# Attention masks of all heads in one 512-column product ahead of the scores, and no rings of node numbers and row indices

## The chip, the cores and the metric

The kernel runs on one core of a Trainium2 chip. The metric is the device time of one execution in microseconds. The median of the runs before the change is 4170.2 us (three runs, 4169.53 to 4171.05).

## What is computed

Two graph layers over 3125 nodes with 256 features and 50000 edges that are sorted by target node.

```python
# gated layer
ei   = concat(x[src], edge_attr_64)
msg  = sigmoid(ei @ Wg + bg) * (relu(ei @ W1 + b1) @ W2 + b2)
x1   = norm(x + norm(segment_sum(msg, dst) + x) * gamma + beta)
# attention layer, run twice: 4 heads of 128, then 1 head of 256; a loop edge for each node is added
m     = xl[src] + xr[dst] + edge_attr_4 @ We          # xl = x @ Wl, xr = x @ Wr
score = sum(leaky_relu(m, 0.2) * att)                 # one number per edge and head
alpha = softmax of score over the edges of one target
out   = segment_sum(alpha * xl[src], dst)             # heads side by side, or their mean
```

After each attention pass come a bias, a normalization and (between the passes) an elu; at the end a residual and a normalization.

## The kernel before, in words

Nodes lie in 26 tiles of 128. Edges are worked off in 416 steps of 128 edges; a step's edges all have their target in one node tile. A table in SBUF (`k["idx"]`, `k["dl"]`) holds for each step the rows to gather and each edge's target number within its tile. Three loops run over the 416 steps: `gated_steps`, then `attention_steps` for the first layer (4 heads, 512 columns) and again for the second (1 head, 256 columns), with projections of the nodes between them. All step loops are written out in full (`every_step`), so a step's number is a constant in each instruction.

The order of each engine's work is the order in the code; engines meet by semaphores. TensorE's body of step i of the attention loop does four things in this order: the scores of step i-2 (L1185 and L1187), the projections m of step i (transposes L1204, in the second layer products L1209, the edge part L1210), the sums of step i-4 (L1220), and the transposes of the exponentials of step i-3 (L1228). In the score block, for each head, products of the attention column (as a 128 x 128 stationary tile) with the leaky tile go into that head's 128 columns of a PSUM bank: one product for a head of the first layer, two for the head of the second. All are f32. Then one bf16 product per head adds the mask: stationary `cold` (0 where the edge belongs to the node's row, -1 elsewhere), moving `bigi`, a diagonal of 1e30. So a score of a foreign edge becomes about -1e30. The block waits for the leaky tile of its step (L1181), and its last product raises `wide_made`.

VectorE then takes the maximum (L1291), makes `cold` of its own step (L1296), the new lower bound and its drop (L1303, L1306), and the leaky tile (L1309) from m and ScalarE's slope (L1239). ScalarE stores the bound (L1243), takes the exponentials of each head (L1247) and copies the transposed exponentials (L1253), which TensorE's sums need. VectorE and ScalarE read the step's tile number from registers that are loaded eight steps at a time (class `Numbers`).

GpSimd gathers rows by indirect DMA into rings of 8 steps (L1170; in the gated loop 4 steps, L621). Ahead of every fourth step it waits for VectorE, copies the next four steps' target numbers and row indices into a two-part ring (`dl`, `ix`; L1160 and L1161, in the gated loop L613 and L614), and waits for its own copy. VectorE waits for these copies in every fourth step before it reads `dl`.

In `setup`, GpSimd makes `ident` and `bigi` (L413 to L418). `U` is 16, `IRING` 4.

Of the kernel before, what the change touches and what calls it, by code (L numbers as in the profile page):

```python
# [24 lines left out]
F32 = mybir.dt.float32  # L25
BF16 = mybir.dt.bfloat16
I32 = mybir.dt.int32

P = 128
# [14 lines left out]
IRING = 4  # L44
# [85 lines left out]
def gnn(nc, a, out):  # L130
    with ExitStack() as whole:
# [33 lines left out]
        k["low"] = sb("low", [P, NT, HEADS])  # L165
        k["den"] = sb("den", [P, NT, HEADS])
        k["ident"] = sb("ident", [P, P])
        k["bigi"] = sb("bigi", [P, P], BF16)
        k["node_row"] = sb("node_row", [P, P])
        k["part"] = sb("part", [P, 1])  # L170
        k["dl"] = sb("dl", [P, ST])
# [80 lines left out]
def setup(nc, a, k, w, sb, ps, sem):  # L252

    with ExitStack() as scope:
# [83 lines left out]
        with nc.Block() as block:  # L338
# [67 lines left out]
            @block.gpsimd  # L406
            def _(pool):
                nc.gpsimd.iota(iot_i[:], [[1, P]], base=0, channel_multiplier=0)
                nc.gpsimd.iota(par_i[:], [[0, 1]], base=0, channel_multiplier=1)
                nc.gpsimd.iota(stp_i[:], [[P, SW]], base=0, channel_multiplier=1)  # L410
                nc.gpsimd.memset(ones[:], 1.0)
                nc.gpsimd.memset(k["den"][:], 1.0)
                nc.gpsimd.memset(k["ident"][:], 0.0)  # L413
                nc.gpsimd.memset(k["bigi"][:], 0.0).then_inc(pool_own, 1)
                pool.wait_ge(pool_own, 1)
                nc.gpsimd.affine_select(out=k["ident"][:], in_=k["ident"][:], compare_op=ALU.not_equal, fill=1.0,
                                        base=0, pattern=[[-1, P]], channel_multiplier=1)
                nc.gpsimd.affine_select(out=k["bigi"][:], in_=k["bigi"][:], compare_op=ALU.not_equal, fill=BIG,  # L418
                                        base=0, pattern=[[-1, P]], channel_multiplier=1).then_inc(consts, 1)
                pool.wait_ge(rows_known, 1)  # L420
                for j in range(SW):
                    at = bass.IndirectOffsetOnAxis(ap=rcol_i[:, j:j + 1], axis=0)
                    nc.gpsimd.indirect_dma_start(out=dwin[:, j], out_offset=None, in_=a["dst"], in_offset=at).then_inc(win_in, 16)
                    nc.gpsimd.indirect_dma_start(out=swin[:, j], out_offset=None, in_=a["src"], in_offset=at).then_inc(win_in, 16)
                    nc.gpsimd.indirect_dma_start(out=ewin[:, j], out_offset=None, in_=a["ea4"], in_offset=at).then_inc(win_in, 16)
                pool.wait_ge(loaded, 16 * 8)
                for t in range(NT):
                    last = nc.gpsimd.tensor_tensor(k["xn"][:, t], k["xn"][:, t], beta[:], ALU.add)
                last.then_inc(xb, 1)
# [129 lines left out]
def gated_steps(nc, a, k, sb, ps, sem):  # L559

    RING = 4
    with ExitStack() as scope:
        ix = sb("g_ix", [P, 2, IRING, 2], I32, scope)
        dl = sb("g_dl", [P, 2, IRING], F32, scope)
        xw = sb("g_xw", [P, RING, 2 * D], F32, scope)
        eat = sb("g_eat", [P, RING, P], F32, scope)
        z = sb("g_z", [P, 2, 2 * D], F32, scope)
# [6 lines left out]
        core_ps = ps("core_ps", [P, 2, 512], scope)  # L574
        sum_ps = ps("sum_ps", [P, 2, 512], scope)

        ix_ready = sem("g_ix_ready", scope)
        xw_in = [sem(f"g_xw_in{i}", scope) for i in range(RING)]
        ea_in = [sem(f"g_ea_in{i}", scope) for i in range(RING)]
        edge_made = sem("g_edge_made", scope)  # L580
# [10 lines left out]
        with nc.Block() as block:  # L591
# [12 lines left out]
            @block.gpsimd  # L604
            def _(pool):
                nc.gpsimd.memset(eat[:], 0.0).then_inc(padded, 1)

                def body(i):
                    half = i.k // IRING % 2
                    if i.k % IRING == 0:  # L610
                        if i.back(2 * IRING).live:
                            pool.wait_ge(msg_made, i.back(IRING + 1).done)
                        nc.gpsimd.tensor_copy(dl[:, half], k["dl"][:, bass.ds(i.s, IRING)])  # L613
                        nc.gpsimd.tensor_copy(ix[:, half], k["idx"][:, bass.ds(i.s, IRING), :]).then_inc(ix_ready, 1)  # L614
                        pool.wait_ge(ix_ready, i.turns(IRING))
                        nc.gpsimd.nop(nofuse=True)
                    if i.back(RING).live:
                        pool.wait_ge(z_made, i.back(RING).done)
                        nc.gpsimd.nop(nofuse=True)
                    at = bass.IndirectOffsetOnAxis(ap=ix[:, half, i.k % IRING, 0:1], axis=0)  # L620
                    nc.gpsimd.indirect_dma_start(out=xw[:, i.slot(RING)], out_offset=None, in_=k["d_xw"],  # L621
                                                 in_offset=at).then_inc(xw_in[i.slot(RING)], 16)
                every_step(body, U, STEPS, 0)
# [48 lines left out]
            def _(dve):  # L672
# [3 lines left out]
                def body(i):  # L676
# [13 lines left out]
                        nc.vector.tensor_tensor(row, row, sum_ps[:, j.slot(2), 0:D], ALU.add).then_inc(added, 1)  # L690
                    j = i.back(2)
                    if j.live:
                        if j.k % IRING == 0:
                            dve.wait_ge(ix_ready, j.turns(IRING))
                        nc.vector.tensor_scalar(hot[:, j.slot(2)], k["node_row"][:], dl[:, j.k // IRING % 2, j.k % IRING:j.k % IRING + 1],
                                                None, ALU.is_equal)
                        dve.wait_ge(core_made, j.done)
                        dve.wait_ge(gate_made, j.done)
                        nc.vector.tensor_tensor(msg[:, j.slot(2)], core_ps[:, j.slot(2), 0:D], gate[:, j.slot(4)],
                                                ALU.mult).then_inc(msg_made, 1)  # L700
# [369 lines left out]
def attention_steps(nc, k, w, sb, ps, sem, layer, heads, ch):  # L1070
# [11 lines left out]
    ahead = layer - 1  # L1082
    n = f"t{layer}_"
    with ExitStack() as own:
        ix = sb(n + "ix", [P, 2, IRING, 2], I32, own)
        dl = sb(n + "dl", [P, 2, IRING], F32, own)
        xl = sb(n + "xl", [P, RING, W], F32, own)
        if layer == 1:
            xr = sb(n + "xr", [P, RING, W], F32, own)
# [16 lines left out]
        turn_ps = ps(n + "turn_ps", [P, 512], own)  # L1106
        sum_ps = ps(n + "sum_ps", [P, 2, 512], own)

        ix_ready = sem(n + "ix_ready", own)
        xl_in = [sem(n + f"xl_in{i}", own) for i in range(RING)]  # L1110
        xr_in = [sem(n + f"xr_in{i}", own) for i in range(RING)]
        ea_in = [sem(n + f"ea_in{i}", own) for i in range(2)]
# [18 lines left out]
        with nc.Block() as block:  # L1131
# [18 lines left out]
            @block.gpsimd  # L1150
            def _(pool):
                nc.gpsimd.memset(ea[:], 0.0).then_inc(padded, 1)

                def body(i):
                    if i.live:
                        half = i.k // IRING % 2
                        if i.k % IRING == 0:
                            if i.back(2 * IRING).live:
                                pool.wait_ge(leaky_made, i.back(IRING + 1).done)
                            nc.gpsimd.tensor_copy(dl[:, half], k["dl"][:, bass.ds(i.s, IRING)])  # L1160
                            nc.gpsimd.tensor_copy(ix[:, half], k["idx"][:, bass.ds(i.s, IRING), :]).then_inc(ix_ready, 1)  # L1161
                            pool.wait_ge(ix_ready, i.turns(IRING))
                            nc.gpsimd.nop(nofuse=True)
                        if i.back(RING).live:
                            pool.wait_ge(sum_made, i.back(RING).done)
                            nc.gpsimd.nop(nofuse=True)
                        for c, side in enumerate("lr"[:3 - layer]):
                            at = bass.IndirectOffsetOnAxis(ap=ix[:, half, i.k % IRING, c:c + 1], axis=0)
                            rows, landed = (xl, xl_in) if side == "l" else (xr, xr_in)
                            nc.gpsimd.indirect_dma_start(out=rows[:, i.slot(RING)], out_offset=None, in_=k[f"d_x{side}{layer}"],  # L1170
                                                         in_offset=at).then_inc(landed[i.slot(RING)], 16)
                every_step(body, U, STEPS, 0)

            @block.tensor
            def _(pe):
                tiles = Numbers(pe, f"{n}row", k["tile_i"], NT - 1, U)

                def body(i):
                    j = i.back(2)
                    if j.live:  # L1180
                        pe.wait_ge(leaky_made, j.done)  # L1181
                        for h in range(heads):
                            o = wide_ps[:, j.slot(2), h * P:(h + 1) * P]
                            for c in range(h * ch // P, (h + 1) * ch // P):
                                nc.tensor.matmul(o, w["att_col"][:, c:c + 1].to_broadcast((P, P)), leaky[:, j.slot(4), c * P:(c + 1) * P],  # L1185
                                                 start=(c == h * ch // P), stop=False, skip_group_check=True)
                            last = nc.tensor.matmul(o, cold[:, j.slot(4)], k["bigi"][:], start=False, stop=True,  # L1187
                                                    skip_group_check=True)
                        last.then_inc(wide_made, 1)
                    if i.live:  # L1190
                        if layer == 1:
# [65 lines left out]
            def _(dve):  # L1257
                tiles = Numbers(dve, f"{n}tile", k["tile_i"], NT - 1, U)

                def body(i):  # L1260
# [30 lines left out]
                        nc.vector.tensor_reduce(top[:, j.slot(2)], wide_ps[:, j.slot(2), 0:HP].rearrange("p (h e) -> p h e", e=P),  # L1291
                                                AX.X, ALU.max).then_inc(top_made, 1)
                    if i.live:
                        if i.k % IRING == 0:
                            dve.wait_ge(ix_ready, i.turns(IRING))
                        nc.vector.tensor_scalar(cold[:, i.slot(4)], k["node_row"][:], dl[:, i.k // IRING % 2, i.k % IRING:i.k % IRING + 1],  # L1296
                                                -1.0, ALU.is_equal, ALU.add)
                    if j.live:
                        dve.wait_ge(top_made, j.done)
# [137 lines left out]
```

## Time and profile before

| what | us |
|---|---|
| median of the runs | 4170.2 |
| the profiled execution's own time | 4168.47 |
| its span, first to last instruction | 4166.7 |
| TensorE busy (share of the span) | 3667.4 (88%) |
| VectorE busy | 3154.4 (76%) |
| ScalarE busy | 2040.7 (49%) |
| GpSimd busy | 1914.7 (46%) |

The three step loops lie at about 160 to 1210 us (gated), 1382 to 3005 us (first attention) and 3226 to 4072 us (second). The duration that a TensorE row gives is longer than the distance to the next row's start, since passes follow one another before the earlier one has drained; the distance between starts is what a pass takes from the stream.

### The profile page before, as it was taken

How to read it: one execution, taken by the hardware profiler on the slowest of the kernel's cores; microseconds unless marked ns; L12 is line 12 of the kernel's file. 1: busy time of each engine (PE TensorE's matmuls, PEld its weight loads, DVE VectorE, ACT ScalarE, POOL GpSimd, SP SyncE). 2: the span in 40 equal slices, each digit the busy share in tenths (PEclk: the TensorE clock that was granted, in tenths of full speed). 3: DMA queues.
4: the chain of work that ended last, by engine and by line, in shares of the span. 5: the costliest groups of instructions: out<-in, count | busy, mean ns of one | idle time of the engine just before them, and what ended most of it. 6: DMA issues, size and time to landing. Idle time of an engine off the chain costs nothing. (4 is left out here: it accounts for less than half of the span.)

```text
span 4166.7 us, 98438 instructions
## 1 busy us (share of the span) xinstructions
PE 3667.4 (88%) x27944; PEld 3104.6 (75%) x27944; DVE 3154.4 (76%) x10860; ACT 2040.7 (49%) x8592; POOL 1914.7 (46%) x2525
## 2 busy tenths in 40 slices
PE   5599999999958799999999999999746998999990
PEld 1366666666633699999999999999635888888880
DVE  4566666666677677777777777777776888888887
ACT  0133333333313566666666666666523555555550
POOL 0544444444433555555555555555246555555543
PEclk9799999999979999999999999999878999999995
DMA  5544444444422444444444454444300333333331
GB/s 192 141 124 116 124 116 123 117 122 118 121 52 110 140 139 141 140 140 140 140 141 140 141 141 140 140 140 140 79 18 30 105 105 105 104 107 104 106 95 35
DMA packets 242723, 486.49 MB, mean 117 GB/s; under 512 B 72622, under 2 KB 122634, under 8 KB 242224
## 3 DMA queue, kind: packets, MB, share of 16 engines
q0 software_dynamic: 120384, 383.36, 32.3%
q1 hardware_dynamic: 111110, 83.98, 6.9%
q10 hardware_dynamic: 10730, 13.14, 0.9%
q8 instruction: 234, 3.83, 0.4%
q14 instruction: 265, 2.17, 0.2%
HBM read 448.28 MB, written 32.04 MB: 115 GB/s over the span
## 5 line engine op out<-in xcount | busy, mean ns | idle before, releaser
L1170 POOL DMA_INDIRECT t_xl<-d_xl,t_ix x832 | 791.2, 951 | 1031.8 <-PE banks L1220 869.7
L1185 PE MATMUL banks<-t_leaky,att_col 128*128 128x128 f32 x4992 | 830.6, 289 | 0.0
L1220 PE MATMUL banks<-t_xl,t_exps_t 128*128 128x128 f32 (+1 forms) x4160 | 739.7, 309 | 94.8 <-ACT t_exps_t L1253 94.6
L1185 PEld LDWEIGHTS banks<-t_leaky,att_col 128*128 128x128 f32 x4992 | 722.2, 191 | 45.0
L1247 ACT ACTIVATE t_exps<-banks,t_low 128x128 f32<-128x128 f32 x2080 | 729.8, 366 | 0.2
L1239 ACT ACTIVATE t_slope<-banks 128x512 f32<-128x512 f32 (+1 forms) x832 | 410.0, 493 | 647.5 <-PE banks L1210 642.2
L1204 PE MATMUL banks<-ident,t_xl 128*128 128x128 f32 x2496 | 697.4, 279 | 28.9 <-DMA t_xr<-d_xr,t_ix 15.8
L1282 DVE SCALAR_TENSOR_TENSOR acc<-acc,t_fade,banks 128x128 f32 (+1 forms) x2080 | 662.0, 368 | 1.0 <-issue 0.3
L1309 DVE TENSOR_TENSOR t_leaky<-banks,t_slope 128x512 f32<-128x512 f32 (+1 forms) x832 | 463.1, 557 | 250.8 <-ACT t_slope L1239 249.5
L1220 PEld LDWEIGHTS banks<-t_xl,t_exps_t 128*128 128x128 f32 x4160 | 529.5, 192 | 122.7 <-ACT t_exps_t L1253 117.9
L682 DVE TENSOR_TENSOR g_z<-banks,g_xw 128x512 f32<-128x512 f32 x416 | 287.7, 692 | 348.5 <-PE banks L632 348.3
L1210 PE MATMUL banks<-t_ea,we 128*128 128x128 bf16 x2496 | 548.5, 220 | 0.0
L621 POOL DMA_INDIRECT g_xw<-d_xw,g_ix x416 | 396.2, 952 | 189.9 <-issue 95.6
L665 ACT ACTIVATE g_rt<-banks 128x256 f32<-128x256 f32 x416 | 159.4, 383 | 647.0 <-PE banks L641 647.0
L1170 POOL DMA_INDIRECT t_xr<-d_xr,t_ix x416 | 393.2, 945 | 139.6 <-issue 139.6
L1187 PE MATMUL banks<-bigi,t_cold 128*128 128x128 bf16 x2080 | 456.2, 219 | 0.0
L1291 DVE TENSOR_REDUCE t_top<-banks 128x4 f32<-128x512 f32 (+1 forms) x832 | 405.3, 487 | 65.2 <-PE banks L1187 64.6
L1204 PE MATMUL banks<-ident,t_xr 128*128 128x128 f32 x1664 | 454.7, 273 | 0.0
L632 PE MATMUL banks<-wee,g_eat 128*128 128x512 f32 x832 | 427.0, 595 | 28.0 <-DMA g_eat<-in_ea64t 28.0
L1247 ACT ACTIVATION_READ_ACCUMULATOR t_exps<-banks,t_low 128x1 f32 x2080 | 431.4, 207 | 0.0
L648 PE MATMUL banks<-w,g_rt 128*128 128x256 f32 x1664 | 428.2, 380 | 0.0
L1204 PEld LDWEIGHTS banks<-ident,t_xl 128*128 128x128 f32 x2496 | 351.3, 141 | 55.1 <-issue 16.9
(191 smaller groups left out, 6716.8 us busy)
## 6 DMA issues: line engine op xcount, KB each, us to landing
t_dlb<-d_dl SPq DMA_DIRECT2D x104, 256.0 KB
g_eat<-in_ea64t SPq DMA_DIRECT2D x416, 32.0 KB, 2.2
t_xl<-d_xl,t_ix POOLq DMA_INDIRECT x832, 3.3
t_ea<-d_ea SPq DMA_DIRECT2D x208, 36.0 KB
d_xw<-s_xws SPq DMA_DIRECT2D x26, 256.0 KB
g_xw<-d_xw,g_ix POOLq DMA_INDIRECT x416
d_xl<-acc SPq DMA_DIRECT2D x26, 256.0 KB
d_xr<-p_xr SPq DMA_DIRECT2D x26, 256.0 KB
```

What stands on the lines that cost most here:

```text
L632: nc.tensor.matmul(edge_ps[:, i.slot(2)], eat[:, i.slot(RING)], k["wee"][:], start=True, stop=True).then_inc(edge_made, 1)
L648: nc.tensor.matmul(o, rt[:, j.slot(2), c * P:(c + 1) * P], k["w2"][:, c], start=(c == 0), stop=False)
L1170: nc.gpsimd.indirect_dma_start(out=rows[:, i.slot(RING)], out_offset=None, in_=k[f"d_x{side}{layer}"], in_offset=at).then_inc(landed[i.slo ...
L1185: nc.tensor.matmul(o, w["att_col"][:, c:c + 1].to_broadcast((P, P)), leaky[:, j.slot(4), c * P:(c + 1) * P], start=(c == h * ch // P), sto ...
L1187: last = nc.tensor.matmul(o, cold[:, j.slot(4)], k["bigi"][:], start=False, stop=True, skip_group_check=True)
L1204: nc.tensor.matmul(o, rows[:, i.slot(RING), cols], k["ident"][:], is_transpose=True, start=(r == 0), stop=False, skip_group_check=True)
L1210: last = nc.tensor.matmul(o, w["we"][:, cols], ea[:, i.k // IRING % 2, i.k % IRING], start=False, stop=True, skip_group_check=True)
L1220: last = nc.tensor.matmul(sum_ps[:, j.slot(2), cols], exps_t[:, j.slot(2), h * P:(h + 1) * P], xl[:, j.slot(RING), cols], start=True, stop ...
L1239: nc.scalar.activation(slope[:, i.slot(2)], m_ps[:, i.slot(2), 0:W], ACT.Copy, scale=SLOPE).then_inc(slope_made, 1)
L1247: last = nc.scalar.activation(exps[:, j.slot(2), cols], wide_ps[:, j.slot(2), cols], ACT.Exp, bias=low[:, j.slot(2), h:h + 1], accum_out=s ...
L1282: last = nc.vector.scalar_tensor_tensor(row, row, fade[:, j.slot(4), h:h + 1], sum_ps[:, j.slot(2), cols], ALU.mult, ALU.add)
L1309: nc.vector.tensor_tensor(leaky[:, i.slot(4)], m_ps[:, i.slot(2), 0:W], slope[:, i.slot(2)], ALU.max).then_inc(leaky_made, 1)
```

## The change

The diagonal `bigi` holds four copies side by side, one per head. In the score block one product, as wide as all heads together (512 columns in the first layer, 128 in the second), writes the mask into the bank first; the products of the heads are added to it. The rings of target numbers and row indices are dropped in all three loops, with their copies and waits: the gathers and VectorE read the table directly.

```diff
-        k["bigi"] = sb("bigi", [P, P], BF16)
+        k["bigi"] = sb("bigi", [P, HEADS, P], BF16)
...
-                                        base=0, pattern=[[-1, P]], channel_multiplier=1).then_inc(consts, 1)
+                                        base=0, pattern=[[0, HEADS], [-1, P]], channel_multiplier=1).then_inc(consts, 1)
...
-                    half = i.k // IRING % 2
-                    if i.k % IRING == 0:
-                        if i.back(2 * IRING).live:
-                            pool.wait_ge(msg_made, i.back(IRING + 1).done)
-                        nc.gpsimd.tensor_copy(dl[:, half], k["dl"][:, bass.ds(i.s, IRING)])
-                        nc.gpsimd.tensor_copy(ix[:, half], k["idx"][:, bass.ds(i.s, IRING), :]).then_inc(ix_ready, 1)
-                        pool.wait_ge(ix_ready, i.turns(IRING))
-                        nc.gpsimd.nop(nofuse=True)
...
-                    at = bass.IndirectOffsetOnAxis(ap=ix[:, half, i.k % IRING, 0:1], axis=0)
+                    at = bass.IndirectOffsetOnAxis(ap=k["idx"][:, i.s, 0:1], axis=0)
...
-                        if j.k % IRING == 0:
-                            dve.wait_ge(ix_ready, j.turns(IRING))
-                        nc.vector.tensor_scalar(hot[:, j.slot(2)], k["node_row"][:], dl[:, j.k // IRING % 2, j.k % IRING:j.k % IRING + 1],
+                        nc.vector.tensor_scalar(hot[:, j.slot(2)], k["node_row"][:], k["dl"][:, j.s:j.s + 1],
...
                         pe.wait_ge(leaky_made, j.done)
+                        nc.tensor.matmul(wide_ps[:, j.slot(2), 0:HP], cold[:, j.slot(4)],
+                                         k["bigi"][:, 0:heads].rearrange("p h e -> p (h e)"), start=True, stop=False, skip_group_check=True)
                         for h in range(heads):
                             o = wide_ps[:, j.slot(2), h * P:(h + 1) * P]
                             for c in range(h * ch // P, (h + 1) * ch // P):
-                                nc.tensor.matmul(o, w["att_col"][:, c:c + 1].to_broadcast((P, P)), leaky[:, j.slot(4), c * P:(c + 1) * P],
-                                                 start=(c == h * ch // P), stop=False, skip_group_check=True)
-                            last = nc.tensor.matmul(o, cold[:, j.slot(4)], k["bigi"][:], start=False, stop=True,
-                                                    skip_group_check=True)
+                                last = nc.tensor.matmul(o, w["att_col"][:, c:c + 1].to_broadcast((P, P)), leaky[:, j.slot(4), c * P:(c + 1) * P],
+                                                        start=False, stop=(c == (h + 1) * ch // P - 1), skip_group_check=True)
                         last.then_inc(wide_made, 1)
```

The attention loops drop their ring in the same way as the gated loop (there GpSimd waited for `leaky_made`, and the tile made from the target numbers is `cold`).

## Rows read from the trace of the kernel before

**Rows 1.** Length; busy us (count) of PE, PEld, DVE, ACT, POOL; clock; DMA; GB/s.
```profile
160.00:1210.00 1050.00, 1036.85 (x4576) 714.15 (x4576) 685.33 (x1701) 333.82 (x833) 427.45 (x621) 0.99 0.43 118
1382.00:3005.00 1623.00, 1586.39 (x14976) 1535.44 (x14976) 1271.40 (x4594) 1107.64 (x4994) 818.23 (x1035) 1.00 0.48 138
3226.00:4072.00 846.00, 760.70 (x7488) 689.45 (x7488) 744.46 (x3330) 485.99 (x2497) 426.64 (x621) 0.99 0.36 104
```

**Rows 2.** TensorE timeline, first attention loop: start, duration, line, operands, count.
```profile
2403.16 1.11 PE L1220 MATMUL banks<-t_xl,t_exps_t 128*128 128x128 f32 x8
...
2404.55 0.39 PE L1185 MATMUL banks<-t_leaky,att_col 128*128 128x128 f32 x2
2404.77 0.22 PE L1187 MATMUL banks<-bigi,t_cold 128*128 128x128 bf16 x1
2404.83 0.44 PE L1185 MATMUL banks<-t_leaky,att_col 128*128 128x128 f32 x2
2405.10 0.22 PE L1187 MATMUL banks<-bigi,t_cold 128*128 128x128 bf16 x1
...
2405.77 0.22 PE L1187 MATMUL banks<-bigi,t_cold 128*128 128x128 bf16 x1
2405.82 0.28 PE L1204 MATMUL banks<-ident,t_xl 128*128 128x128 f32 x1
...
2406.94 1.11 PE L1220 MATMUL banks<-t_xl,t_exps_t 128*128 128x128 f32 x8
```

**Rows 3.** Timeline of TensorE, gated loop: bf16 of 256 columns, then f32.
```profile
601.86 0.27 PE L649 MATMUL banks<-b2s,ones 128*128 128x256 bf16 x1
601.96 0.60 PE L655 MATMUL banks<-g_msg,g_hot 128*128 128x256 f32 x2
602.40 1.02 PE L632 MATMUL banks<-wee,g_eat 128*128 128x512 f32 x2
```

**Rows 4.** Waits, 1382 to 3005 us: total us, times, longest.
```profile
POOL t_xl L1170 <- PE banks L1220: 618.7, 395, 2.7
...
PE banks L1220 <- ACT t_exps_t L1253: 21.0, 54, 1.4
```

**Rows 5.** Waits, 3226 to 4072 us.
```profile
PE banks L1220 <- ACT t_exps_t L1253: 73.6, 55, 1.7
```

**Rows 6.** Timeline of all engines, first attention loop, around a register load.
```profile
2405.41 0.60 ACT L1253 COPY t_exps_t<-banks 128x512 f32<-128x512 f32 x1
...
2407.74 0.16 DVE L1303 SCALAR_TENSOR_TENSOR t_low<-t_top,low 128x4 f32<-128x4 f32 x1 [0.83 <-issue]
...
2409.02 0.19 ACT L1243 COPY low<-t_low 128x4 f32 x1 [1.28 <-DVE t_fade L1306]
...
2411.24 1.16 PE L1220 MATMUL banks<-t_xl,t_exps_t 128*128 128x128 f32 x8 [0.35 <-ACT t_exps_t L1253]
```

**Rows 7.** Timeline of TensorE, score block of the second attention loop.
```profile
3704.53 0.61 PE L1185 MATMUL banks<-t_leaky,att_col 128*128 128x128 f32 x4
3704.98 0.22 PE L1187 MATMUL banks<-bigi,t_cold 128*128 128x128 bf16 x1
3705.04 0.28 PE L1204 MATMUL banks<-ident,t_xl 128*128 128x128 f32 x1
```

**Rows 8.** Timeline of GpSimd at the start of the first attention loop.
```profile
1376.47 0.18 POOL L1160 COPY t_dl<-dl 128x4 f32<-128x4 f32 x1
...
1377.60 1.02 POOL L1170 DMA_INDIRECT t_xl<-d_xl,t_ix  x1 [0.82 <-POOL t_ix L1161]
```

**Rows 9.** Waits, 160 to 1210 us.
```profile
POOL g_dl L613 <- DVE g_msg L699: 408.8, 102, 4.2
DVE g_z L682 <- PE banks L632: 348.3, 414, 10.2
```

**Rows 10.** Timeline of the setup: the diagonal made, its first user.
```profile
2.23 0.29 POOL L418 TENSOR_SCALAR_AFFINE_SELECT bigi<-bigi 128x128 bf16<-128x128 bf16 x1
...
37.01 0.22 DVE L480 CAST node_row<-s_iot_i 128x128 f32<-128x128 int32 x1
```

More of the change, by code:

```diff
@@ L562, in gated_steps @@
     with ExitStack() as scope:
-        ix = sb("g_ix", [P, 2, IRING, 2], I32, scope)
-        dl = sb("g_dl", [P, 2, IRING], F32, scope)
         xw = sb("g_xw", [P, RING, 2 * D], F32, scope)
@@ L575, in gated_steps @@
         sum_ps = ps("sum_ps", [P, 2, 512], scope)
-        ix_ready = sem("g_ix_ready", scope)
         xw_in = [sem(f"g_xw_in{i}", scope) for i in range(RING)]
@@ L1084, in attention_steps @@
     with ExitStack() as own:
-        ix = sb(n + "ix", [P, 2, IRING, 2], I32, own)
-        dl = sb(n + "dl", [P, 2, IRING], F32, own)
         xl = sb(n + "xl", [P, RING, W], F32, own)
@@ L1107, in attention_steps @@
         sum_ps = ps(n + "sum_ps", [P, 2, 512], own)
-        ix_ready = sem(n + "ix_ready", own)
         xl_in = [sem(n + f"xl_in{i}", own) for i in range(RING)]
@@ L1155, in body @@
                     if i.live:
[L1156 to L1163, printed above, removed]
                         if i.back(RING).live:
@@ L1167, in body @@
                         for c, side in enumerate("lr"[:3 - layer]):
-                            at = bass.IndirectOffsetOnAxis(ap=ix[:, half, i.k % IRING, c:c + 1], axis=0)
+                            at = bass.IndirectOffsetOnAxis(ap=k["idx"][:, i.s, c:c + 1], axis=0)
                             rows, landed = (xl, xl_in) if side == "l" else (xr, xr_in)
@@ L1293, in body @@
                     if i.live:
-                        if i.k % IRING == 0:
-                            dve.wait_ge(ix_ready, i.turns(IRING))
-                        nc.vector.tensor_scalar(cold[:, i.slot(4)], k["node_row"][:], dl[:, i.k // IRING % 2, i.k % IRING:i.k % IRING + 1],
+                        nc.vector.tensor_scalar(cold[:, i.slot(4)], k["node_row"][:], k["dl"][:, i.s:i.s + 1],
                                                 -1.0, ALU.is_equal, ALU.add)
```

## The prediction

> **What bounds the kernel now.** I read the three step loops separately, first by a table of busy time per stretch [rows 1]. TensorE is busy 99% of the gated loop (1036.85 of 1050 us), 98% of the first attention loop (1586.39 of 1623 us) and 90% of the second (760.70 of 846 us), at a granted clock of 0.99 to 1.00, so at 2.4 GHz. VectorE is at 65%, 78% and 88%. A busy TensorE may still be waiting inside, so the second view is the order in time of its own instructions, by their start times. In the first attention loop one step runs from 2403.16 to 2406.94 and has no idle mark in between: 3.78 us [rows 2]. That loop is paced by TensorE's instruction stream; a shorter stream is a shorter step. The third view is the list of waits: TensorE waits before the sums (L1220) 54 times for 21.0 us in the first loop [rows 4] and 55 times for 73.6 us in the second [rows 5]. That is about once in 8 steps (416/8 = 52), 0.40 us and 1.42 us each; what makes it is worked out below.
>
> **The wide mask, first attention loop.** An f32 product stands in the trace as a pair of passes (the x2 of each head). The score block of a step goes [rows 2]: pair at 2404.55, mask at 2404.77, pair at 2404.83, mask at 2405.10, two more heads alike, last mask at 2405.77, next transpose at 2405.82. So the pair of the first head takes 0.22 us, a mask 0.05 to 0.06 us, and a pair that stands behind a mask 0.27 us. The block takes 1.27 us, 0.15 to 0.17 of it the 0.05 us that three pairs lose behind a short mask.
>
> Why they lose it: a short bf16 pass (0.055 us) is too brief to cover the weight load of the f32 pass behind it. The gated loop shows the opposite case [rows 3]: a bf16 product of 256 columns (601.86 to 601.96) is followed by two f32 passes of 256 columns in 0.44 us, 0.22 each, with nothing lost. So a mask of 256 columns or more covers the load.
>
> After the change the block is one mask of 512 columns and four pairs. No row has 512 bf16 columns; the bounds are 2 x 0.10 = 0.20 us from the 256-column row and 4 x 0.055 = 0.22 us from the 128-column rows. I take 0.21, as between them. Four pairs at 0.22 are 0.89 (eight passes at 0.111). New block 1.10 us, against 1.27: 0.17 us a step, 416 x 0.17 = 70.7 us. The mask's own weight load lies behind the exponentials' transposes as the first pair's does now.
>
> A rule speaks against this term. The Trainium skill (TensorE: Matmul & The Clock Gate, Step-by-step: what each phase is for) says that the next tile's weights load while the present one's matmul runs, and its section Back-to-back issue gap puts a gap at columns / 2.4 GHz + 2.5 ns. By that, as an estimate from the page, four masks of 128 columns and one of 512 differ by 7.5 ns a step, 3 us in all. The trace agrees for long passes only: behind the 256-column bf16 product nothing is lost, behind the short one a pair takes 0.27 and not 0.22 us.
>
> **What is late next there.** Once in 8 steps VectorE loads eight tile numbers into registers ahead of L1303 (idle 0.83 us, released by "issue"), ScalarE loads its own ahead of L1243 (starts 2409.02, 1.28 us idle), and the chain scores, maximum, exponentials, copy reaches TensorE's sum at 2411.24, 0.35 us late [rows 6]. This chain runs from the end of one score block to the sum of the next step, and the only work of TensorE between that gets shorter is one score block. So each such wait grows by 0.17 us: 52 x 0.17 = 8.8 us are given back. In ordinary steps the copy starts at 2405.41 and takes 0.60, the sum starts at 2406.94: 0.93 us of slack, 0.76 after. Term: -70.7 + 8.8 = **-62 us**, between -75 (mask at 0.20, no growth of the wait) and -54 (0.15 a step, full growth).
>
> **The mask moved ahead, second attention loop.** One head: as many instructions as before (one mask, two pairs), only the order changes. Now the pairs start at 3704.53, the mask at 3704.98, the transpose at 3705.04 [rows 7]: 0.51 us. The first pair stands behind a transpose and pays nothing. After the change it stands behind a short mask, which in the first loop costs 0.27 instead of 0.22. So 0.055 + 0.27 + 0.22 = 0.55 to 0.56: 0.045 us a step more, 416 x 0.045 = 18.7 us. A longer step eases this loop's wait: its anchor, the end of the projections that ScalarE takes, lies two bodies ahead of the sum that waits, so it shrinks by 0.09 us each, 52 x 0.09 = 4.7 us. Term: **+14 us**. Bounds: 0, if the load is pulled further ahead, and +19, if the wait doesn't shrink. A gain is excluded, as the same columns still pass. By that rule of the Trainium skill this term would be nothing; the pairs of 0.27 us speak against it.
>
> **The rings dropped.** GpSimd loses two copies and a wait on its own semaphore every fourth step, in three loops. They lie beside its waits for TensorE: 618.7 us in the first attention loop [rows 4]. VectorE loses a wait that was long satisfied. Gathers come earlier, but none is waited for except at a loop's start. There the copies start at 1376.47 and the first gather at 1377.60 [rows 8]; without them it goes 1.13 us earlier, and TensorE's first transpose waits for that landing. Two attention loops: **-2.3 us**. In the gated loop GpSimd also loses its wait for the message (408.8 us, 102 times); next it waits for z four steps back. Nothing comes of it, since VectorE there waits for TensorE's edge product (348.3 us, 414 times) and not for gathered rows [rows 9]; bounds 0 and -1.1 at the start. If that cover were gone, gathers would set the step, which an earlier issue can only help.
>
> The wider diagonal costs GpSimd one select and one memset of four times the width; the select takes 0.29 us at 2.23, and its first user, VectorE, gets to it at 37.01 [rows 10]. Nothing; uncovered it would be under 2 us. The score block's wait (L1181, for the leaky tile) now stands ahead of the mask instead of the first pair, with the same things queued behind it, so it costs nothing.
>
> **Sum.** -62 + 14 - 2.3 = -50.3 on the profiled execution's 4168.47 us (span 4166.7): 4118.2. The median of the runs shown is 1.7 above that execution: **4120 us**.
>
> **Rivals.**
> 1. The order in the second loop is free, or the wait in the first doesn't grow. For it: the loads are pulled ahead in general, and the growth is argued from one chain. Against: 0.27 us behind every short mask. Each alone gives about -64 or -59: 4106 to 4111; both -73: 4097. Chance 0.20.
> 2. Loads are hidden everywhere and 0.27 us has another cause that stays. Then the merge and the order both bring nothing, only the starts: 4168. Against it stand the two sorts of pair in every step. For it stands the rule of the Trainium skill told above (TensorE: Matmul & The Clock Gate, Step-by-step: what each phase is for). Chance 0.04.
> 3. Slower: the first loop is closed by the ring TensorE, ScalarE, VectorE and not by TensorE's stream. Then the 0.17 us comes back as a wait before every sum, not each eighth, while the second loop still pays its 14 to 19 us: 4170 + 14 - 2 = 4182, up to 4187. It decides where the cut of a step exceeds the slack ahead of the sum, 0.93 us in an ordinary step; with 0.17 that is far off. For it: VectorE is busy 78% of that loop [rows 1]. Chance 0.04.
> 4. The wide product is carried out as four, each with its load: the first loop as before, the second with its cost, about 4182 as well. Nothing in the profile speaks for it. Chance 0.02.
>
> **Numbers.** Forecast 0.70, within 4108 to 4136 by its own bounds. Rivals 1 and the low end of the terms reach 4094; the upper end, -54 + 19 and nothing at the starts, gives 4135, and I add 5 us for what lies above. Range 4094 to 4140. A difference of 0.2%, 8 us, is about what can be told from no change. Faster 0.90 (forecast and rival 1), same 0.04 (rival 2), slower 0.06 (rivals 3 and 4).
>
> **What would show it.** Right: in the first loop a step of 3.61 us, one mask of about 0.21 us from its start to the first pair, every pair 0.22; the waits at L1220 near 0.57 us, still once in 8 steps. In the second loop a first pair of 0.27 us, a step 0.045 us longer, and a shorter wait once in 8. No change in the gated loop. Wrong: waits at L1220 in every step (rival 3); pairs of 0.27 us in the first loop still (rival 2); a block of 0.51 us in the second (rival 1). The forecast fails also if the mask of 512 columns takes well over 0.22 us: each 0.1 us costs 42 us.

## The result, and the profile after

The changed kernel takes 4117.2 us (median of four runs, 4114.4 to 4121.4); the kernel before, on the same chip, 4170.6 us. The ratio is 0.9872, with a 95% interval of 0.9855 to 0.9889: 53 us, or 1.3%, faster. The forecast was 4120, in a range of 4094 to 4140. The profiled execution took 4121.39 us, 47.1 less than the one before the change; it was the longest of the four, so the terms below are compared with -47.1.

The page of the changed kernel: span, busy time, and two groups (line, engine, operands, count; busy us, mean ns; idle time ahead and what ended it).

```profile
span 4119.6 us, 95006 instructions
...
PE 3613.8 (88%) x26696; PEld 3055.3 (74%) x26696; DVE 3160.5 (77%) x10860; ACT 2039.5 (50%) x8592; POOL 1808.4 (44%) x1901
...
L1196 PE MATMUL banks<-t_xl,t_exps_t 128*128 128x128 f32 (+1 forms) x4160 | 739.6, 308 | 96.4 <-ACT t_exps_t L1229 96.4
...
L1163 PE MATMUL banks<-t_leaky,att_col 128*128 128x128 f32 x4992 | 716.1, 280 | 0.0
```

TensorE is busy 53.6 us less than before, and its share of the span is still 88%. The sums, L1220 before, are now L1196; the scores are L1163, the mask L1158, the transposes L1180. The three loops after, with the columns of [rows 1]:

```profile
160.00:1210.00 1050.00, 1036.76 (x4576) 713.02 (x4576) 686.29 (x1690) 333.97 (x833) 391.92 (x415) 0.99 0.43 118
1382.00:2945.00 1563.00, 1516.42 (x13728) 1468.99 (x13728) 1267.51 (x4593) 1107.63 (x4994) 782.40 (x829) 0.99 0.49 144
3167.00:4024.00 857.00, 778.23 (x7488) 708.85 (x7488) 751.92 (x3330) 484.43 (x2497) 391.53 (x415) 0.99 0.35 102
```

The gated loop is what it was: GpSimd lost 206 instructions there, TensorE's busy time moved by 0.1 us. The first attention loop lost 1248 products of TensorE, three masks in each of 416 steps. How long each loop runs is read from its first and last sum, in the view of one line's instructions (durations min/median/max in ns, then the first and last start). Before:

```profile
L1220 PE MATMUL banks<-t_xl,t_exps_t x3328: 274/275/378, 1398.9 to 2994.2; 128*128 128x128 f32 x196
...
L1220 PE MATMUL banks<-t_xl,t_exps_t x832: 378/407/484, 3237.9 to 4065.6; 128*128 128x256 f32 x167
```

After:

```profile
L1196 PE MATMUL banks<-t_xl,t_exps_t x3328: 275/275/527, 1401.4 to 2934.0; 128*128 128x128 f32 x196
...
L1196 PE MATMUL banks<-t_xl,t_exps_t x832: 379/435/741, 3178.9 to 4018.0; 128*128 128x256 f32 x167
```

So the first loop went from 1595.3 to 1532.6 us (-62.7, forecast -62) and the second from 827.7 to 839.1 (+11.4, forecast +14). What is left of -47.1 is a first sum that comes 2.5 us later (1398.9 to 1401.4), 1.2 us more between the loops (243.7 to 244.9) and 0.5 at the end.

TensorE's timeline in the first attention loop, to be held against [rows 2]:

```profile
2407.53 1.11 PE L1196 MATMUL banks<-t_xl,t_exps_t 128*128 128x128 f32 x8
...
2408.91 0.38 PE L1158 MATMUL banks<-bigi,t_cold 128*128 128x512 bf16 x1
2409.12 1.05 PE L1163 MATMUL banks<-t_leaky,att_col 128*128 128x128 f32 x8
2410.02 0.27 PE L1180 MATMUL banks<-ident,t_xl 128*128 128x128 f32 x1
...
2411.13 1.11 PE L1196 MATMUL banks<-t_xl,t_exps_t 128*128 128x128 f32 x8
```

The mask takes 0.21 us of the stream (2408.91 to 2409.12), the eight f32 passes 0.90, the block 1.11 instead of 1.27, and a step 3.60 instead of 3.78 us. In the second loop, against [rows 7]:

```profile
3705.43 0.22 PE L1158 MATMUL banks<-bigi,t_cold 128*128 128x128 bf16 x1
3705.49 0.66 PE L1163 MATMUL banks<-t_leaky,att_col 128*128 128x128 f32 x4
3705.99 0.27 PE L1180 MATMUL banks<-ident,t_xl 128*128 128x128 f32 x1
```

The block grew from 0.51 to 0.56 us: 0.06 for the mask and 0.50 for two pairs, of which one stands behind the short mask. The waits of the first attention loop (total us, times, longest), which answer to [rows 4]:

```profile
POOL t_xl L1146 <- PE banks L1196: 597.9, 397, 6.4
...
PE banks L1196 <- ACT t_exps_t L1229: 30.7, 55, 1.4
```

and of the second, which answers to [rows 5]:

```profile
PE banks L1196 <- ACT t_exps_t L1229: 65.7, 54, 1.7
```

Still once in 8 steps: 0.56 instead of 0.39 us in the first loop, 1.22 instead of 1.34 in the second.

### The profile page after: what moved, and what is told of

Its sections match the earlier page's. It is cut to its first block and busy times, and to the rows that moved or that the text cites. A ratio compares the mean times of both kernels' runs of the same rounds, so it can differ in the third digit from the quotient of the medians.

```text
span 4119.6 us, 95006 instructions
## 1 busy us (share of the span) xinstructions
PE 3613.8 (88%) x26696; PEld 3055.3 (74%) x26696; DVE 3160.5 (77%) x10860; ACT 2039.5 (50%) x8592; POOL 1808.4 (44%) x1901
## 3 DMA queue, kind: packets, MB, share of 16 engines
q8 instruction: 224, 3.67, 0.4%
## 5 line engine op out<-in xcount | busy, mean ns | idle before, releaser
L1146 POOL DMA_INDIRECT t_xl<-d_xl,idx x832 | 786.1, 945 | 1056.7 <-PE banks L1196 1032.1
L1196 PE MATMUL banks<-t_xl,t_exps_t 128*128 128x128 f32 (+1 forms) x4160 | 739.6, 308 | 96.4 <-ACT t_exps_t L1229 96.4
L1223 ACT ACTIVATE t_exps<-banks,t_low 128x128 f32<-128x128 f32 x2080 | 730.3, 366 | 0.2
L1180 PE MATMUL banks<-ident,t_xl 128*128 128x128 f32 x2496 | 693.2, 278 | 28.2 <-DMA t_xr<-d_xr,idx 14.8
L1163 PE MATMUL banks<-t_leaky,att_col 128*128 128x128 f32 x4992 | 716.1, 280 | 0.0
L1163 PEld LDWEIGHTS banks<-t_leaky,att_col 128*128 128x128 f32 x4992 | 656.9, 191 | 20.3
L610 POOL DMA_INDIRECT g_xw<-d_xw,idx x416 | 393.2, 945 | 634.9 <-DVE g_z L671 631.1
L1196 PEld LDWEIGHTS banks<-t_xl,t_exps_t 128*128 128x128 f32 x4160 | 530.2, 192 | 123.3 <-ACT t_exps_t L1229 118.6
L1180 PE MATMUL banks<-ident,t_xr 128*128 128x128 f32 x1664 | 455.3, 274 | 0.0
L1146 POOL DMA_INDIRECT t_xr<-d_xr,idx x416 | 393.0, 945 | 140.0 <-issue 126.3
L1180 PEld LDWEIGHTS banks<-ident,t_xl 128*128 128x128 f32 x2496 | 354.2, 142 | 44.6 <-issue 15.9
L1204 PE MATMUL banks<-ident,t_exps 128*128 128x128 f32 x2080 | 363.9, 273 | 4.8 <-ACT t_exps L1223 4.8
```

Source lines behind the costliest of these rows:

```text
L1163: last = nc.tensor.matmul(o, w["att_col"][:, c:c + 1].to_broadcast((P, P)), leaky[:, j.slot(4), c * P:(c + 1) * P], start=False, stop=(c = ...
L1180: nc.tensor.matmul(o, rows[:, i.slot(RING), cols], k["ident"][:], is_transpose=True, start=(r == 0), stop=False, skip_group_check=True)
L1196: last = nc.tensor.matmul(sum_ps[:, j.slot(2), cols], exps_t[:, j.slot(2), h * P:(h + 1) * P], xl[:, j.slot(RING), cols], start=True, stop ...
L1223: last = nc.scalar.activation(exps[:, j.slot(2), cols], wide_ps[:, j.slot(2), cols], ACT.Exp, bias=low[:, j.slot(2), h:h + 1], accum_out=s ...
```

## The experiments

The theory: an f32 product loses 0.05 us behind a bf16 product of 128 columns, because its weights are not yet loaded; width ends that in the first loop, the new order causes it in the second. The edits are given in short, against the changed kernel where nothing else is said. Four kernels (the old order in the second loop alone, the four masks, the rings kept, the bf16 products first) ran beside the kernel before at 4174.2 us, the other four beside it at 4168.8; ratios are to these.

**The old order in the second loop alone** (the first keeps the wide mask ahead).

```diff
-  wide mask, start=True, stop=False
+  if layer == 1: wide mask, start=True, stop=False
...
+  if layer == 2: mask behind the pairs, start=False, stop=True
```

> The changed kernel, but in the second attention loop the mask product stands behind the two score pairs again, as before the change; the first loop keeps its wide mask ahead. Theory (short cover): an f32 pass whose weight load lies behind a bf16 pass of only 128 columns starts about 0.055 us late, so the second loop's step goes from 1.825 back to 1.778 us, its once-in-8 wait grows from 65.7 back to about 74 us in all, and the time falls by 11 to 12 us, to about 4106 us. First loop unchanged at 3.605 us a step. Rival (the order is free, and the longer step of the second loop comes from the gathers that start earlier without the ring): step stays 1.825 us, time 4117 us.

Measured: 4110.7 us, ratio 0.9847 (0.9831 to 0.9863). TensorE's timeline in the second loop, then the first and last sum:

```profile
3707.11 0.61 PE L1164 MATMUL banks<-t_leaky,att_col 128*128 128x128 f32 x4
3707.56 0.22 PE L1167 MATMUL banks<-bigi,t_cold 128*128 128x128 bf16 x1
3707.61 0.28 PE L1184 MATMUL banks<-ident,t_xl 128*128 128x128 f32 x1
```

```profile
L1200 PE MATMUL banks<-t_xl,t_exps_t x832: 379/407/483, 3180.3 to 4008.1; 128*128 128x256 f32 x167
```

The block is back at 0.50 us and the loop at 827.8, as before the change; the wait at the sums is 73.7 us again. The order by itself costs the second loop 11.3 us.

**Four masks of 128 columns, ahead of the scores.** It has the new order, but the old width and count.

```diff
-  one mask product over all heads
+  for h in range(heads): mask product of head h, start=(h == 0), stop=False
```

> The changed kernel, but the mask is written by one product of 128 columns per head, all four ahead of the scores: as many instructions as before the change, in the new order. Theory (short cover): only one f32 pass stands behind a short mask instead of three, so the score block of the first loop is 4 x 0.056 + 0.165 + 7 x 0.112 = 1.17 us against 1.11 with the wide mask and 1.28 before; the step is 3.66 us, the time 25 us less about 3 for a shorter wait above the changed kernel, about 4139 us. Rival (the gain comes from the three products and three weight loads fewer in each step, 0.058 us each): step as before at 3.78 us, time about 4178 us.

Measured: 4138.5 us, 0.9918 (0.9902 to 0.9935). Timeline of the first loop:

```profile
2402.85 1.11 PE L1197 MATMUL banks<-t_xl,t_exps_t 128*128 128x128 f32 x8
...
2404.24 0.39 PE L1159 MATMUL banks<-bigi,t_cold 128*128 128x128 bf16 x4
2404.46 1.11 PE L1164 MATMUL banks<-t_leaky,att_col 128*128 128x128 f32 x8
2405.41 0.27 PE L1181 MATMUL banks<-ident,t_xl 128*128 128x128 f32 x1
...
2406.52 1.11 PE L1197 MATMUL banks<-t_xl,t_exps_t 128*128 128x128 f32 x8
```

Four short masks in a row take 0.22 us, the wide one 0.21, so the count of instructions costs next to nothing. The eight f32 passes take 0.95 instead of 0.90: one short mask stands ahead of an f32 pass, not four. A step is 3.67 us: 0.11 of the 0.18 is gained, and the rest, 0.07, is the width.

**The rings kept**, with only the diagonal and the score block changed.

> The kernel before with the wide mask ahead alone: the rings of target numbers and row indices stay, with their copies and waits. Theory: the rings lie beside the bound in all three loops, so steps are 3.605 and 1.825 us as in the changed kernel, and the time is within 3 us of it, 4115 to 4120 us; only the first gather of a loop is about 0.9 us later. Rival (the rings' copies and waits pay part of the gain, by earlier gathers or by freeing GpSimd and VectorE): over 8 us slower than the changed kernel, 4125 us or more, with more waits in the attention loops.

Measured: 4117.7 us, 0.9866 (0.985 to 0.9883), the same as the whole change. Its first sum comes at 1399.6 us, that of the changed kernel at 1401.4. The rings bring nothing that these runs can tell.

**The wide mask behind the scores**, in both loops.

```diff
-  wide mask start=True; pairs start=False
+  pairs start=(c == 0), stop=False; wide mask start=False, stop=True
```

> The changed kernel, but the wide mask stands behind the scores in both loops (in the second loop as a1). Theory (short cover): the width alone matters in the first loop, as no f32 pass stands behind a short mask in either place: block 8 x 0.112 + 0.216 = 1.11 us, step 3.605 us, so the same time as a1 within 3 us. Rival (being ahead of the scores matters there, as the maximum can start right after the last score pass): first loop's waits at the sums grow, 5 us or more above a1.

Measured: 4111.2 us, 0.9862 (0.9846 to 0.9879), the same as the old order in the second loop alone, within the intervals. In the first loop its place is free, width is what counts. (In the second loop this kernel has the old order.)

**bf16 products first in the projections, transposes last** (on top of the old order in the second loop). If short bf16 passes ahead of f32 passes are the cost, the sums behind the edge part must pay it too.

```diff
-  transposes (start=r == 0), tile products, edge part (stop=True)
+  tile products (start=part == 0), edge part, transposes (last one stop=True)
```

> On top of the order put back in the second loop (a1), the projections of a step are written bf16 products first (edge part, in the second layer the tile products too), f32 transposes last, so that the f32 sums stand behind a transpose of 0.109 us and not behind the edge part of 0.055 us. Same instructions, same count. Theory (short cover): the sums' first pass falls from 0.165 to 0.112 us in the first loop and from 0.272 to 0.216 us in the second, steps 3.55 and 1.72 us; part is given back in the once-in-8 waits (0.05 to 0.11 us each, 3 to 6 us in all a loop), and in the second loop VectorE, which needs about 1.75 us a step, may set the pace: 17 to 33 us less than a1, 4073 to 4089 us. Rival (the late first pass of the sums is the wait for the copied exponentials, not the load): no change against a1, about 4106 us.

Measured: 4098.4 us, 0.9818 (0.9802 to 0.9835): 12 us less than without it, and less than was expected. Timeline of the first loop:

```profile
2402.64 0.27 PE L1190 MATMUL banks<-ident,t_xr 128*128 128x128 f32 x1
2402.75 1.06 PE L1200 MATMUL banks<-t_xl,t_exps_t 128*128 128x128 f32 x8
2403.64 0.60 PE L1208 MATMUL banks<-ident,t_exps 128*128 128x128 f32 x4
```

The sums' eight passes now take 0.89 us, and the step 3.56. The second loop did not get shorter (829.2 us against 827.8): its ordinary steps fell to 1.72 us, but TensorE's own load of tile numbers, once in 8 steps, now lies open ahead of the tile products (that step takes 2.00 us), and the wait at the sums stayed (72.9 us). That was the miss.

**Register loads moved ahead of waits** (on top of the old order in the second loop, without the new order of the projections). The once-in-8 wait was put down to ScalarE's and VectorE's loads of tile numbers [rows 6]. Here ScalarE loads them at the start of its step, ahead of its wait for m, and VectorE ahead of its wait for the scores.

```diff
 # ScalarE
+  if i.back(2).live: tiles.of(i.back(2).s)
...
 # VectorE
+  tiles.of(j.s)
   dve.wait_ge(wide_made, j.done)
```

> On top of a1 (order put back in the second loop). The loads of the next eight tile numbers into registers are moved ahead in two engines' programs: on ScalarE to the start of the step, ahead of its wait for the projections, on VectorE behind the accumulation of sums, ahead of its wait for the scores. Nothing else. Theory (chain of register loads): TensorE's wait once in 8 steps comes from these two loads standing one after the other in the chain scores, maximum, bound, exponentials, copy, sums. In the first loop both are then covered (ScalarE idles 1.1 us a step, VectorE's accumulation takes 1.0 us): its 30.7 us of waits go to under 8. In the second loop ScalarE's is covered and about 0.5 of VectorE's 0.83 us: the 73.7 us go to 15 to 45. Together 50 to 80 us less than a1: 4030 to 4060 us. Rival (the wait has the period of the ring of 8 gathered steps, and comes from the gathers or GpSimd): no change, 4108 us.

Measured: 3993.9 us, 0.9581 (0.9565 to 0.9597). Waits of the first loop, then of the second:

```profile
PE banks L1200 <- ACT t_exps_t L1235: 2.9, 4, 1.4
...
PE banks L1200 <- ACT t_exps_t L1235: 3.1, 11, 0.7
```

The waits at the sums are gone in both loops, and the time fell by 0.0266 of 4170, 111 us, more than expected. The loops explain it: 1493.8 and 754.7 us from first to last sum. The second lost 73.1, which is its wait; the first 38.8 against the changed kernel, some 11 us more than the 27.8 that its wait gave up. The starts of the sums show where most of these 11 us lay: in the same places. In the changed kernel the step into a sum that waits takes 4.28 us and the step behind it 3.65, against 3.60 for the others (medians); with the loads early all eight take 3.60. That is 0.72 us each time, of which the view of waits counts 0.56: the pass ahead of the wait is on record as 0.22 us long, 0.055 of which the stream needs, and the other 0.165 count as busy.

**ScalarE's load alone** (VectorE's stays where it was).

> As b1, but with ScalarE's load alone moved ahead; VectorE's stays between the maximum and the bound. Theory: the two loads add up in the chain, about 0.8 us each, so moving one takes up to 0.8 us from each once-in-8 wait: in the first loop (0.59 us each) it goes whole, in the second (1.37 us each) about 0.6 to 0.8 us go. 30 plus 30 to 40 us less than a1: 4038 to 4052 us. Rival (the loads overlap, the later one alone counts): no change or below 10 us.

Measured: 4032.4 us, 0.9672 (0.9656 to 0.9688). Waits, again of both loops:

```profile
PE banks L1200 <- ACT t_exps_t L1235: 3.2, 5, 1.4
...
PE banks L1200 <- ACT t_exps_t L1235: 34.1, 55, 0.9
```

Moving ScalarE's load alone ends the wait in the first loop and takes 39.6 of 73.7 us in the second (0.72 us a time); moving VectorE's too takes the rest. VectorE's load was not moved alone, so it stays open whether that would have ended the first loop's wait as well.

**All together**, on top of the old order in the second loop: bf16 first, the loads early, and TensorE's own load moved behind the projections of the step before.

> a1 with the bf16 products ahead of the transposes in the projections (a4), both register loads early (b1), and TensorE's own register load of the second loop moved behind the projections of the step before. Theory: the steps of a4 (3.56 and 1.72 us) stay, TensorE's load no longer stands open at the head of the projections (the 2.0 us step once in 8 of a4), and the once-in-8 waits are those of b1. In the second loop VectorE may now set the pace at about 1.75 to 1.8 us a step. First loop 20 us less than b1, second 0 to 20: 4000 to 4035 us. Rival (VectorE or the chain of engines holds the step at 1.78 us or more, so the shorter stream brings nothing in the second loop): 20 us less than b1 and no more.

Measured: 3974.4 us, 0.9532 (0.9516 to 0.9548), 4.7% under the kernel before and the fastest of all. The second loop takes 753.6 us, no less than the 754.7 with the loads alone: a shorter stream of TensorE brings nothing there any more. Its window (columns as in [rows 1]) and VectorE's bounds in the timeline of an ordinary step:

```profile
3110.00:3870.00 760.00, 752.95 (x7484) 685.47 (x7484) 730.30 (x3321) 489.57 (x2495) 388.16 (x412) 1.00 0.39 114
```

```profile
3499.93 0.16 DVE L1286 SCALAR_TENSOR_TENSOR t_low<-t_top,low 128x1 f32<-128x1 f32 x1
...
3501.68 0.16 DVE L1286 SCALAR_TENSOR_TENSOR t_low<-t_top,low 128x1 f32<-128x1 f32 x1
```

VectorE is busy 730.3 of 760 us, 96%, and no row of it between these two has an idle mark: 1.75 us a step. TensorE's 99% in the same row does not make it the bound, as its passes count as busy past their share of the stream, which needed 1.72 us in ordinary steps above. So VectorE is the next bound. The 415 steps at 1.75 make 726 us; its step with the register load takes 1.88 (median), once in 8 some 0.13 us more, which makes about 7 of the other 27, and the rest was not traced.

## Why the prediction held, and where it missed

**First attention loop: held.** The block was put at 1.10 us and is 1.11, the mask at 0.21 and is 0.21, the step at 3.61 and is 3.60. The kernel with four short masks ahead shows the cause, and not only the sum: the same number of products, but one loss of 0.05 us instead of three. That it is the weight load which comes late can be read from the rows of the loads (PEld) in the score block of [rows 2]. Before, then after:

```profile
2404.77 0.30 PEld L1185 LDWEIGHTS banks<-t_leaky,att_col 128*128 128x128 f32 x2
...
2405.77 0.14 PEld L1204 LDWEIGHTS banks<-ident,t_xl 128*128 128x128 f32 x1
2405.83 0.14 PEld L1204 LDWEIGHTS banks<-ident,t_xr 128*128 128x128 f32 x1
```

```profile
2408.91 1.07 PEld L1163 LDWEIGHTS banks<-t_leaky,att_col 128*128 128x128 f32 x8
```

In both kernels the load for the first f32 pass begins together with the mask (2404.77 and 2408.91). It takes 0.19 us, and the next one starts 0.11 us behind it (0.30 for two). The short mask holds the stream for 0.055 us, half of that distance, and the first pass behind it is on record as 0.33 us long instead of 0.275; the wide mask holds the stream for 0.21. The transpose behind a short mask loses nothing, though it is f32 too: its load and the next stand 0.06 us apart. No run changes the load alone.

**What is late next: held.** The wait at the sums was to grow to 0.57 us and stay at once in 8. It is 0.56, 55 times: 9.7 us given back, 8.8 forecast. The starts of the sums agree: the step into a sum that waits takes 4.27 us before and 4.28 after (medians), so nothing of the merge is gained in it. The cause named for it, the loads of tile numbers, is shown by the kernels that move them: with ScalarE's load moved the wait in this loop is 3.2 us.

**Second loop: the sign and the mechanism held, one term was mis-sized.** The block grew by 0.05 us as forecast (0.045 x 416 = 18.7), and the old order took it back. But the wait was to shrink by 4.7 us, 0.09 a time, on the reading that its anchor lies two bodies ahead; it shrank by 7.9, over the same 52 places 0.15 a time. The step that failed is that count of bodies: three would give 0.14. That it is three was not tested, nor whether the anchor lies with another engine. The term came out at +11.4 instead of +14.

**The starts: missed.** -2.3 us were counted for gathers that go 1.13 us earlier at the start of each attention loop. The start of the first loop, before (beside [rows 8]) and after:

```profile
1375.57 0.95 POOL L1152 MEMSET t_ea<- 128x1024 bf16 x1 [3.58 <-POOLq L159]
...
1383.64 0.45 PE L1204 MATMUL banks<-ident,t_xl 128*128 128x128 f32 x1 [15.21 <-DMA t_xr<-d_xr,t_ix]
...
1396.04 0.66 PE L1228 MATMUL banks<-ident,t_exps 128*128 128x128 f32 x4 [2.81 <-ACT t_exps L1247]
```

```profile
1376.38 0.95 POOL L1136 MEMSET t_ea<- 128x1024 bf16 x1 [3.59 <-POOLq L159]
1377.48 0.99 POOL L1146 DMA_INDIRECT t_xl<-d_xl,idx  x1 [0.15 <-issue]
...
1383.51 0.45 PE L1180 MATMUL banks<-ident,t_xl 128*128 128x128 f32 x1 [14.28 <-DMA t_xr<-d_xr,idx]
...
1396.22 1.11 PE L1204 MATMUL banks<-ident,t_exps 128*128 128x128 f32 x4 [3.17 <-ACT t_exps L1223]
```

The copies are gone and the gather follows the memset directly, as the prediction said: from the memset to the first transpose it took 7.13 instead of 8.07 us, so 0.94 of the 1.13 us arrived there. But the memset itself came 0.8 us later than before, and the first transpose stood at 1383.51 against 1383.64. Later in the start TensorE is idle for 3.17 us, and then ran at the lower of its two clock levels (1.2 GHz, granted 0.52), where the kernel before had 2.4 GHz: from these transposes to the first sum it took 5.18 instead of 2.86 us. The window of the changed kernel, then that of the kernel before:

```profile
1395.00:1400.00 5.00, 3.78 (x17) 3.57 (x18) 1.18 (x2) 3.71 (x20) 1.88 (x2) 0.52 0.62 216
```

```profile
1395.00:1400.00 5.00, 3.96 (x38) 3.87 (x39) 2.10 (x6) 4.40 (x22) 2.94 (x5) 1.00 0.69 216
```

In all these kernels the first sum comes between 1397.4 and 1402.4 us, with no order by whether the rings are there. The granted clock of this window sorts them: six kernels at 1.00 have their first sum at 1397.4 to 1399.6 us, four at 0.52 to 0.77 have it at 1401.4 to 1402.4. So a microsecond earlier at this place is lost in a scatter of five, and the kernel that keeps the rings takes as long. The failed step is that an earlier gather ends the start earlier. The zero terms held: the gated loop (TensorE 1036.85 to 1036.76 us), the copies beside GpSimd's waits (still 597.9 us of them), the select in the setup.

**The sum: near in part by luck.** On the profiled execution -50.3 was forecast and -47.1 came: the starts and what lies outside the two loops were slower than forecast by 6.5 us, the second loop faster by 2.6 and the first by 0.7. Then the median lies 4.2 us below the profiled execution, where the forecast had put it 1.7 above. That 4120 and 4117.2 are so close rests on these misses going opposite ways. Added up again, the forecast's own bounds are 4107 to 4135, a microsecond below the printed ones; nothing hangs on it.

**The rivals.** The first (the order is free, or the wait doesn't grow) falls by the second loop's block of 0.56 us and by the 30.7 us of waits. The second (loads hidden everywhere) falls by the step of 3.60 us. Its rule, that the next weights load while the present matmul runs (the Trainium skill, TensorE: Matmul & The Clock Gate, Step-by-step: what each phase is for), is borne out by the traces only as far as the pass in flight is long enough: behind 512 bf16 columns the eight f32 passes take 0.90 us, behind 128 columns 0.95. The formula that the prediction took from the same page (the Trainium skill, TensorE: Matmul & The Clock Gate, Back-to-back issue gap), which the section gives for a single product that stands alone, fits the masks: 0.22 us for four short ones and 0.21 for the wide one. The loss lies in the pass behind. The third (a ring of engines paces the first loop) falls because waits came in 55 steps and not in 416; the fourth (the wide product carried out as four, each with its load) because no f32 pass behind it starts late. Another engine does become the bound in the end, but only in the second loop and after another 110 us are gone: VectorE.

## What to carry to other kernels

Where f32 products follow short bf16 products on TensorE, look at the start-to-start distance of the first f32 pass; merging the short ones or putting them elsewhere in the bank's sum takes the loss away. Here an order was free where a transpose, and no f32 product, stood behind the short pass. Read small periodic waits as closely as busy shares: 0.4 and 1.3 us once in 8 steps led to two register loads, and moving these two calls ahead of a wait brought twice what the change itself brought.

## What the runs showed of the hardware

A load of eight tile numbers into registers holds up its engine's program: 0.83 us of idle marked "issue" on VectorE [rows 6], and 0.72 us of TensorE's wait in the second loop for ScalarE's alone. Placed on ScalarE ahead of a wait that the engine has anyway it cost nothing that these runs can tell; on VectorE in the second loop of the last kernel the step with the load still takes 1.88 us (median), an ordinary one 1.75. An f32 product, whose weight load begins with the pass ahead of it, loses 0.05 us behind a bf16 pass of 128 columns and nothing behind one of 512. And a TensorE that idled 3.17 us in the start-up of a loop got half the clock for a stretch of the next 5 us, while an idle time of 2.81 us at the same place in the kernel before left it at 1.00. The length of the idle time alone does not decide in these runs: the kernel that keeps the rings idled 3.16 us at this place and had 1.00 in the same window, the one with ScalarE's load alone 2.06 us and had 0.77. What decides stays open.
